# Post-norm attention and mixture of experts: the last groups of the first stage run in an order of their own on each engine

**Profile.** The page is one execution under the profiler, slowest core; times in us unless marked ns, Lnnn a source line. Parts: engine busy times, 40 slices in busy tenths (PEclk is TensorE's granted clock), DMA queues, the critical chain, the costliest instruction groups (busy, mean ns, idle before and its releaser), DMA issues.

```text
span 499.0 us, 11008 instructions
## 1 busy us (share of the span) xinstructions
PE 424.9 (85%) x2710; PEld 340.8 (68%) x2710; DVE 359.8 (72%) x1589; ACT 332.3 (67%) x824; POOL 258.0 (52%) x261
## 2 busy tenths in 40 slices
PE   2578898899999999997978666989999999999930
PEld 0345676788888888886755433757889888889820
DVE  4385678889999999889655460456888888888850
ACT  1445689999999999977785510545676667676610
POOL 2022244326665655656645450035677777777772
PEclk9999999999999999999976897899999999999985
DMA  5421011112221111121111134434433433443200
GB/s 178 156 85 43 23 42 44 42 44 87 75 75 55 59 60 66 65 76 43 45 43 55 65 132 148 118 118 130 127 106 108 123 108 105 116 118 106 81 0 0
DMA packets 28949, 40.80 MB, mean 82 GB/s; under 512 B 5402, under 2 KB 21542, under 8 KB 28762
## 3 DMA queue, kind: packets, MB, share of 16 engines
q1 hardware_dynamic: 21866, 26.43, 18.4%
q0 software_dynamic: 6016, 12.74, 7.3%
q10 hardware_dynamic: 1008, 0.93, 0.6%
HBM read 23.50 MB, written 18.41 MB: 84 GB/s over the span
## 4 chain that ended last, share of the span: by engine, by line
PE 57%; ACT 9%; issue 7%; SPq 6%; DVE 4%; POOL 3%; DMA 1%; POOLq 0%; DVEq 0%; ACTq 0%
PE ps_kv L1200 7%; PE ps_kv L1201 6%; PE ps_y L1035 5%; PE ps_kv L1140 3%; PE ps_kv L1115 3%; PE ps_z L1035 3%; PE ps_y L1210 3%; PE ps_t L1032 2%; PE ps_kv L1116 2%; PE ps_t L1148 2%; ACT yT L935 2%; PE ps_q L1035 2%; PE ps_z L1156 2%; PE ps_y L1211 2%; PE ps_t L1193 2%
## 5 line engine op out<-in xcount | busy, mean ns | idle before, releaser
L502 POOL DMA_INDIRECT out<-xs x92 | 92.6, 1007 | 48.9 <-DVE xs L861 30.8
L474 POOL TENSOR_TENSOR pv<-kv,prob 128x512 f32<-128x512 f32 x51 | 53.9, 1084 | 108.2 <-DVE prob L685 108.2
L1011 ACT ACTIVATE silu<-ps_kv,xs 128x128 f32<-128x128 f32 x184 | 57.6, 364 | 46.7 <-PE ps_kv L1201 45.9
L463 POOL DMA_INDIRECT queue_dram<-x1g,slot x64 | 63.9, 998 | 27.1 <-issue 16.7
L829 DVE SCALAR_TENSOR_TENSOR hid<-ps_kv,xs,silu 128x128 f32<-128x128 f32 x184 | 55.8, 344 | 16.4 <-ACT silu L1011 16.2
L1200 PE MATMUL ps_kv<-wall,xsT 128*128 x184 | 58.0, 398 | 0.6
L1201 PE MATMUL ps_kv<-wall,xsT 128*128 x184 | 55.7, 385 | 0.0
L1201 PEld LDWEIGHTS ps_kv<-wall,xsT 128*128 128x128 f32 x184 | 35.6, 193 | 5.1
L1004 ACT ACTIVATE xsT<-ps_t 128x128 f32<-128x128 f32 x92 | 25.1, 272 | 19.4 <-PE ps_t L1193 19.0
L861 DVE TENSOR_SCALAR xs<-xs,o_mv,o_rs 128x128 f32<-128x128 f32 x92 | 31.8, 349 | 7.7 <-POOL o_rs L497 7.0
L497 POOL TENSOR_TENSOR o_rs<-o_ve,minus_half 128x4 f32<-128x4 f32 x23 | 24.5, 1066 | 24.1 <-DVE o_ve L856 24.0
(11 more groups left out here) (163 smaller groups left out, 1099.0 us busy)
## 6 DMA issues: line engine op xcount, KB each, us to landing
xs<-queue_dram SPq DMA_DIRECT2D x92, 130.0 KB, 2.1
x_both<-in_L_attn_input_feature SPq DMA_DIRECT2D x31, 256.0 KB, 2.9
queue_dram<-pad SPq DMA_DIRECT2D x22, 130.0 KB, 1.9
wall<-in_experts SPq DMA_DIRECT2D x1, 1728.0 KB, 10.9
out<-xs POOLq DMA_INDIRECT x92, 2.5
queue_dram<-x1g,slot POOLq DMA_INDIRECT x64, 2.6
queue_dram<-pad ACTq DMA_DIRECT2D x7, 130.0 KB, 3.3
packed<-in_packed SPq DMA_DIRECT2D x1, 674.5 KB, 4.1
```

Source lines behind the costliest of these rows:

```text
L463: pool.indirect_dma_start(queue_dram, bass.IndirectOffsetOnAxis(ap=slot[:, rg, i:i + 1], axis=0), x1g[:, rg, i], None).then_inc(s_queue[rg ...
L474: ins = pool.tensor_tensor(pv[:, j].rearrange("p g (h d) -> p g h d", h=HEADS), kv[:, G * rg + j:G * rg + j + G, 1].rearrange("p g (h d) - ...
L502: pool.indirect_dma_start(out_rows, bass.IndirectOffsetOnAxis(ap=xs[:, rb, WHERE:WHERE + 1].bitcast(U32), axis=0), xs[:, rb, D:2 * D], Non ...
L1011: ins = act.activation(silu[:, q, k], ps_h[q][:, 2 * k], ACT.Silu, scale=xs[:, rb, SCORE + k:SCORE + k + 1])
```

**Old kernel.**

| | before |
|---|---|
| median of 3 runs | 505.19 us (503.48 to 505.95) |
| profiled execution, own time | 500.83 us |
| its span | 499.0 us |
| mean granted TensorE clock | 0.956 |
| busy: PE, DVE, ACT, POOL | 424.9, 359.8, 332.3, 258.0 us |

**Task.**

```python
def attn(x):
    x = layer_norm(x, g1, b1)
    q, k, v = x @ Wq + bq, x @ Wk + bk, x @ Wv + bv
    out_f = local_attn(windows(q, False), windows(k, False), windows(v, False))[:, :, 1, :]
    out_r = local_attn(windows(q, True), windows(k, True), windows(v, True))[:, :, 1, :]
    out = concatenate([out_f, out_r], axis=2) @ Wfb + bfb
    out = layer_norm(out + x, g2, b2)
    return gelu(out @ Wo + bo)

def ffn(x):
    scores = softmax(xt @ gate_w.T)
    top_scores, sel = top_k(scores, 2)
    # each token, times its score, through its two experts
    h = silu(xe @ w1[e]) * (xe @ w3[e]);  out_routed += h @ w2[e]
    out = (silu(xt @ w1s) * (xt @ w3s)) @ w2s      # the shared expert, every token
    return out + out_routed

x = _layernorm(x + attn(x))
x = _layernorm(x + ffn(x))
```

**Modification.** On every engine the common loop of the first stage stops after step 18. What is left of groups LAST-6 to LAST (10 to 16) is written out call by call, in a list of its own for each engine. The inverse roots of those groups are taken one kind and one group at a time, in six pairs of instructions (end_hub 0 to 5), instead of three kinds at once per step. The shared expert's output of groups LAST-5 to LAST goes to the queries' bank ps_q, which is free by then, instead of ps_z, and the two products of the shared expert and the scatters are split into parts between which other work can stand. Two table loads of ScalarE are placed by hand differently, and the products that only keep TensorE busy write to ps_t1. The helpers that are left out below (y_spread, x1_spread, mark, weigh, turned_y, normal_y, out_of_attention and so on) hold the same instructions as the loop's parts that they replace.

```diff
--- before.py
+++ after.py
@@ -49,6 +49,11 @@
 WORDS = -(-BLOCKS // BATCH)
 EPS_ATTN, EPS_OUT = 1e-6, 1e-5
 EXP_LN = "natural_log_exp_and_others"
+GELU = "gelu_and_others"
+LAST = NG - 1
+LAST_HUBS = NG + 2
+HUB_OF_X1 = {LAST - 3: 0, LAST - 2: 2, LAST - 1: 4, LAST: 5}
+HUB_OF_Y = {LAST - 1: 1, LAST: 3}
 SILU = "silu_and_others"
...
+        end_mv = sb("end_mv", [P, 6, G, 2])
+        end_log = sb("end_log", [P, 6, G])
+        end_rs = sb("end_rs", [P, 6, G])
+        end_nb = sb("end_nb", [P, 6, G])
...
+        def end_hub(n):
+            return LAST_HUBS + n + 1
...
-            over_groups(body, NG + 9)
+            over_groups(body, NG + 2)
...
+            def scatter_part(g, i):
+                pool.wait_ge(s_slot, g)
+                pool.wait_ge(s_meta, g)
+                pool.wait_ge(s_mix, g)
+                for k in range(2 * i, 2 * i + 2):
+                    pool.indirect_dma_start(queue_dram, bass.IndirectOffsetOnAxis(ap=slot[:, g % RING, k:k + 1], axis=0),
+                                            x1g[:, g % RING, k], None).then_inc(s_queue[g % RING], 16)
+            values(LAST)
+            scatter_part(LAST - 6, 0)
+            residual(LAST - 2)
+            scatter_part(LAST - 6, 1)
+            scatter_part(LAST - 5, 0)
+            scatter_part(LAST - 5, 1)
+            residual(LAST - 1)
+            scatter_part(LAST - 4, 0)
+            residual(LAST)
+            scatter_part(LAST - 4, 1)
+            for g in range(LAST - 3, NG):
+                scatter_part(g, 0)
+                scatter_part(g, 1)
...
-            def shared_sum(h, rh):
+            def shared_sum(h, rh, bank=ps_z):
                 apart(dve, done(h, 1))
                 dve.wait_ge(s_shout, done(h, 1))
-                dve.tensor_tensor(x1g[:, rh, :, D:2 * D], ps_z[:], x1g[:, rh, :, 0:D], ALU.add).then_inc(s_mix, 1)
+                dve.tensor_tensor(x1g[:, rh, :, D:2 * D], bank[:], x1g[:, rh, :, 0:D], ALU.add).then_inc(s_mix, 1)
...
-            over_groups(body, NG + 8)
+            over_groups(body, NG + 2)
...
+            def aggregate(n, kind, g):
+                if kind == 1:
+                    dve.wait_ge(s_bn, g + 5)
+                else:
+                    dve.wait_ge(s_obn, g)
+                for i in range(G):
+                    ins = dve.bn_aggr(end_mv[:, n, i], ln_st[:, kind, i])
+                ins.then_inc(s_agg, 1)
+            def means(n):
+                dve.wait_ge(s_agg, end_hub(n))
+                dve.wait_ge(s_rs, end_hub(n))
+                dve.scalar_tensor_tensor(end_nb[:, n], end_mv[:, n, :, 0], -1.0, end_rs[:, n],
+                                         ALU.mult, ALU.mult).then_inc(s_nb, 1)
+            def choose(h):
+                gate_which(h)
+                gate_bit(h)
+                gate_below(h)
...
+            def shared_mix(h):
+                shared_sum(h, h % RING, ps_q)
+            aggregate(0, 2, LAST - 3)
+            y_spread(LAST - 1)
+            aggregate(1, 1, LAST - 1)
+            places(LAST - 5)
+            means(0)
+            means(1)
+            slots(LAST - 5)
+            shared_hidden(LAST - 5)
+            gate_best(LAST - 4)
+            choose(LAST - 4)
+            x1_spread(LAST - 2)
+            aggregate(2, 2, LAST - 2)
+            shared_mix(LAST - 5)
+            mark(LAST - 4)
+            weigh(LAST - 4)
+            means(2)
+            y_spread(LAST)
+            aggregate(3, 1, LAST)
+            shared_hidden(LAST - 4)
+            gate_best(LAST - 3)
+            means(3)
+            choose(LAST - 3)
+            places(LAST - 4)
+            mark(LAST - 3)
+            slots(LAST - 4)
+            x1_spread(LAST - 1)
+            aggregate(4, 2, LAST - 1)
+            shared_mix(LAST - 4)
+            shared_hidden(LAST - 3)
+            weigh(LAST - 3)
+            gate_best(LAST - 2)
+            means(4)
+            choose(LAST - 2)
+            places(LAST - 3)
+            mark(LAST - 2)
+            shared_mix(LAST - 3)
+            x1_spread(LAST)
+            slots(LAST - 3)
+            aggregate(5, 2, LAST)
+            shared_hidden(LAST - 2)
+            weigh(LAST - 2)
+            places(LAST - 2)
+            gate_best(LAST - 1)
+            slots(LAST - 2)
+            means(5)
+            choose(LAST - 1)
+            shared_mix(LAST - 2)
+            mark(LAST - 1)
+            shared_hidden(LAST - 1)
+            places(LAST - 1)
+            slots(LAST - 1)
+            weigh(LAST - 1)
+            shared_mix(LAST - 1)
+            gate_best(LAST)
+            choose(LAST)
+            mark(LAST)
+            shared_hidden(LAST)
+            places(LAST)
+            slots(LAST)
+            weigh(LAST)
+            shared_mix(LAST)
             dve.wait_ge(s_count, 1)
...
-            over_groups(body, NG + 8)
+            over_groups(body, NG + 2)
...
+            def last_roots(n, eps):
+                act.wait_ge(s_agg, end_hub(n))
+                act.activation(end_log[:, n], end_mv[:, n, :, 1], ACT.Ln, bias=eps).then_inc(s_log, 1)
+                act.wait_ge(s_log, end_hub(n))
+                act.activation(end_rs[:, n], end_log[:, n], ACT.Exp, scale=-0.5).then_inc(s_rs, 1)
+            def normal_x1(g):
+                rg = g % RING
+                if g in HUB_OF_X1:
+                    n = HUB_OF_X1[g]
+                    act.wait_ge(s_nb, end_hub(n))
+                    shift, scale = end_nb[:, n], end_rs[:, n]
+                else:
+                    act.wait_ge(s_nb, hub(g + 6))
+                    shift, scale = ln_nb[:, g % 2, 2], ln_rs[:, g % 2, 2]
+                act.wait_ge(s_queue[rg], slot_count(g - RING, rg, 16 * G))
+                for i in range(G):
+                    ins = act.activation(x1g[:, rg, i, 0:D], r3[:, g % 2, i], ACT.Identity, bias=shift[:, i:i + 1],
+                                         scale=scale[:, i:i + 1])
+                ins.then_inc(s_x1, 1)
...
+                ins.then_inc(s_yh, 1)
+            gate_exponentials(LAST - 5)
+            exponentials(LAST)
+            normal_x1(LAST - 4)
+            last_roots(0, eps_out)
+            turned_x1(LAST - 4)
+            turned_y(LAST - 2)
+            last_roots(1, eps_attn)
+            act.preload_act_table_set(GELU)
+            shared_tanh(LAST - 5)
+            gelu(LAST - 2)
+            normal_x1(LAST - 3)
+            normal_y(LAST - 1)
+            attention(LAST)
+            shared_tanh(LAST - 4)
+            act.preload_act_table_set(EXP_LN)
+            gate_exponentials(LAST - 4)
+            last_roots(2, eps_out)
+            turned_x1(LAST - 3)
+            turned_y(LAST - 1)
+            normal_x1(LAST - 2)
+            last_roots(3, eps_attn)
+            gelu(LAST - 1)
+            normal_y(LAST)
+            turned_x1(LAST - 2)
+            shared_tanh(LAST - 3)
+            act.preload_act_table_set(EXP_LN)
+            gate_exponentials(LAST - 3)
+            turned_y(LAST)
+            last_roots(4, eps_out)
+            gelu(LAST)
+            normal_x1(LAST - 1)
+            shared_tanh(LAST - 2)
+            act.preload_act_table_set(EXP_LN)
+            gate_exponentials(LAST - 2)
+            turned_x1(LAST - 1)
+            last_roots(5, eps_out)
+            shared_tanh(LAST - 1)
+            normal_x1(LAST)
+            gate_exponentials(LAST - 1)
+            turned_x1(LAST)
+            shared_tanh(LAST)
+            gate_exponentials(LAST)
             act.preload_act_table_set(SILU)
             act.wait_ge(s_padding, 2)
             act.wait_ge(s_tab, TABLE)
...
-            over_groups(body, NG + 8)
+            over_groups(body, NG + 2)
...
+            def turn_y(g):
+                pe.wait_ge(s_yh, g)
+                pe.wait_ge(s_gz, g - 1)
+                pe.wait_ge(s_mix, LAST - 6)
+                for i in range(G):
+                    mm = pe.transpose(ps_z[:, i], yh[:, g % 2, i], ident)
+                mm.then_inc(s_yt, 1)
...
+            def shared_a(g):
+                pe.wait_ge(s_x1T, g)
+                pe.wait_ge(s_kv, NG)
+                pe.wait_ge(s_shid, g - 1)
+                pe.matmul(ps_sa, wall[:, E, 0], x1T[:, g % 2].rearrange("p g d -> p (g d)"), start=True, stop=True).then_inc(s_shmm, 1)
+            def shared_b(g):
+                pe.matmul(ps_sb, wall[:, E, 1], x1T[:, g % 2].rearrange("p g d -> p (g d)"), start=True, stop=True).then_inc(s_shmm, 1)
+            def shared_out(g):
+                pe.wait_ge(s_shid, g)
+                pe.wait_ge(s_mix, g - 1)
+                pe.wait_ge(s_prod, NG)
+                for i in range(G):
+                    mm = pe.matmul(ps_q[:, i], sh_hT[:, i], wall[:, E, 2], start=True, stop=True, skip_group_check=True)
+                mm.then_inc(s_shout, 1)
+            out_of_attention(LAST - 1)
+            turn_x1(LAST - 4)
+            turn_y(LAST - 2)
+            shared_a(LAST - 5)
+            positions(LAST - 5)
+            output(LAST - 2)
```

(180 more changed lines are left out.)

**After the run.** The kernel now needs 3.5% less time.

| | before | after |
|---|---|---|
| median | 504.47 us | 487.61 us |
| ratio | | 0.9648 (95%: 0.9594 to 0.9703) |
| profiled execution, own time | 500.83 us | 487.67 us |
| span, mean granted clock | 499.0 us, 0.956 | 485.8 us, 0.949 |
| last shared sum begins | 293.56 us | 281.00 us |

The medians differ by 16.9 us, the two traces by 13.2. The ratio leaves out one slow execution of the four after, 491.3 us at a granted clock of 0.916. The second stage, from its first read to the end of the span, takes 194.1 and 193.1 us. So 12.3 of the trace's 13.2 us lie ahead of that read.

What follows compares the result with a forecast made beforehand. The prediction took the last group's chain, with each engine's fixed order, to bound the end of the first stage; 505.2 us less 12 us there, second stage unchanged, gave 493.2 us, range 488 to 501.

Steps and rivals of the forecast that it cites:

- the chain of the last group: End of the first stage: no engine is the limit; the last group's chain, with each engine's fixed order, bounds it.
- about 23 us out of 38: Last group, output of attention (248.95 us) to logits (286.99 us), 38 us: about 23 us are work and hand-overs.
- the saving in the tail: Steps 19 to 24 of the first stage: last shared sum at 282 us instead of 294.25, so 12 us fewer.
- the floor: Rest of the first stage: PE's work at full clock is 40 us, so it ends at 274 us at the earliest.
- 8 us of waits: End of the first stage: some 8 us of waits left over the floor of PE and ACT, last sum at 282 us.
- the last scatter follows the last sum as before: End of the first stage, before: last sum written at 294.25 us, last scatter issued at 299.19, landing 4.5 us later.
- a floor of 281 us: POOL after 241.6 us: 28 scatters of 1.28 us and three sums left, its last estimated at 281 us at the earliest.
- the table loads stay about the same: Moved, not removed: the change keeps the same matrix work and about the same number of table loads.
- The four small roots more: Changed steps of the first stage: the change adds four small roots.
- The sum 505.2 - 12 = 493.2: Whole kernel: 505.2 us less 12 us in the first stage, second stage unchanged, gives 493.2 us.
- The way to slower: Rest of the first stage: lower clock throughout, 22.2 us of work takes 44, sum at 309, total 520 us; slower 0.07.

**Why the prediction was right in its direction and too small in its size.**

The main cause is the order. With the new order alone, the shared output in its old bank and the roots joined, the kernel took 491.1 us against 505.0 before: 13.9 of the 17 us. Apart from two table loads fewer (35 instead of 37, 1.28 us each) no work goes away. What goes away is time in which an engine with fixed order stood before an operand of an older group while one of a younger group was ready. For the last group, from the end of its output of attention to the end of its logits, the traces have 38.0 us before and 23.45 after (253.09 to 276.54). The 14.6 us come from three places: 4.7 us between y and its roots, 5.3 between the GELU and the statistics of the sum, 3.8 between those statistics and their roots; what is left is 0.8 us. The whole tail of the first stage, from the first work of step 19 on TensorE (PE) to the first read of the second stage, went from 70.7 to 56.0 us.

Point by point:

- That no engine is the limit at the end of the first stage, but the chain of the last group, was right. It put the work and the hand-overs of that chain at about 23 us out of 38, and the chain after measures 23.45, but that this fits is luck: ten gaps of 0.4 to 1.9 us in which the next operand stood ready make up some 9 of the 23.45 us, the longest the 1.9 us for which the roots waited for DVE (268.27 to 270.18). The work itself is some 14 us, an estimate from the same rows.
- The step that failed is the saving in the tail: full-clock work of PE to 274 us (the floor) and 8 us of waits on top put the end of the last shared sum at 282 us instead of 294.25, so 12 us fewer. The 8 us were a guess and too many. In the trace it does end at 281.68, but that is luck, as the tail of this execution began 2.5 us later than that of before (236.69 instead of 234.18). From the tail's own start the last sum ends at 60.1 us before and at 45.0 after, 15.1 fewer, so some 5 us of waits are left over the 40 us of work and not 8; up to the first read of the second stage the saving is 14.8 us. With the roots joined in the changed kernel it is 45.9 us to the last sum.
- That the last scatter follows the last sum as before was slightly off. Before, it is issued 4.9 us behind the end of the last sum, after, 6.0. GpSimd (POOL), a floor of 281 us in the prediction, became the last link: from 273.64 us it issues the twelve scatters of groups 14 to 16 at 1.275 us each with no wait for data, up to 287.67. So the end now hangs on the shared sum of group 14, at 272.8 us, and an earlier sum of group 16 would bring nothing by itself. The Trainium skill, "DMA: Bandwidth & Descriptors", section "Issuing engine by pattern", puts indirect DMAs on GPSIMD; all 64 scatters are issued there in this kernel.
- That the table loads stay about the same was right: 35 instead of 37 in the kernel, and loads of 1.28 us still stand in the chain. The four small roots more did not come: ScalarE (ACT) has 69 instructions for logarithms and roots in both. The Trainium skill, "ScalarE activation tables: per-element evaluation and per-set limits", section "What a function is on this engine", gives 1283 ns for one table load; the trace agrees with 1.28 us.
- The sum 505.2 - 12 = 493.2, with 488 as the lower end, had a second term at nothing. The saving was counted in one trace and taken from the median of others. The profiled execution of before took 500.83 us, 3.6 less than the 504.47 of the comparison, at a granted clock of 0.956, while 42 executions of the same kernel have a median clock of 0.94. The profiled execution after took 487.67 us, just its median. The 16.9 us are thus 14.8 in the tail (12 were forecast) and 0.9 in the second stage, less the 2.5 by which this tail began later, and 3.7 by which the old kernel usually runs slower than its trace shows. With 14.8 for 12 alone the sum would have come to 490.4 us, inside the range. The other terms are differences between executions in parts that the change leaves alone, or at the old kernel's usual clock, and how they divide is not shown.
- The way to slower, that the lower clock holds for the whole rest, did not come: the stretch from 254 to 274 us has 0.91 instead of 0.66. In the old tail PE idles in front of the positions and logits (3.24 us up to 281 us, 1.3 up to 255), and half-speed stretches follow, in which a product of the shared expert takes 1.9 us for its two parts instead of 1.0. The new order closes most of the gaps; one of 1.44 us is left up to 267.9 us, and its stretch from 269 to 274 us has 0.66.

How far is the clock a cause of its own? With idle products in PE's gaps and the old order, the kernel took 500.75 us against 505.04, ratio 0.9933, and its executions had clocks of 0.954 to 0.969. So about 4 us of the median go with the clock of the whole execution, and they are of the size of the 3.7 us above. That they are lost in the tail is not shown: with the idle products the tail in the trace was 70.8 us long, where the two traces of the old kernel have 70.7 and 72.7. With the shared output alone in its other bank and the old order, the stretch from 254 to 274 us even had the full clock, and the tail was 70.5 us long; with the new order it was 56.0, at 0.91. So a higher clock in that stretch does not make the tail short. The clock may be a second, smaller part of the gain of the median: whether the new order takes those 4 us too was not isolated. The Trainium skill, "TensorE: Matmul & The Clock Gate", section "HAM oscillation — how this bites in real kernels", tells of kernels whose PE falls back to the lower clock in its idle gaps. The traces agree in part, with 0.50 between 259 and 264 us before, behind gaps of 1.3 and 1.4 us, and 1.00 in the same stretch after:

```profile
259.00:264.00 5.00, 4.60 (x22) 3.48 (x22) 1.96 (x14) 2.88 (x4) 0.00 (x0) 0.50 0.08 27
...
259.00:264.00 5.00, 4.56 (x40) 3.87 (x39) 4.79 (x32) 4.91 (x9) 2.08 (x3) 1.00 0.09 28
```

(The first line is before, the second after.) But in the trace of the old order with the bank alone changed, gaps of 1.3 and 1.4 us stand in a stretch that keeps 1.00.

The bank is a second cause, once the order is new. With the shared output alone put back in ps_z the new order took 490.5 us, and PE waited 2.8 us for that bank; against 487.6 us this is 2.9 us, in intervals that overlap. In the traces it is more: the two with the new order and ps_z have tails of 60.9 and 61.1 us, the two with ps_q 56.0 and 56.9. Of the 14.8 us of the tail the order alone gives 9.6 and the bank under it the rest. In the old order the bank alone brought a ratio of 0.9932, and its tail in the trace was as long as before, so no gain in the tail shows without the new order. The split roots bring nothing that is measured: joined again in the changed kernel, 486.2 us and a ratio of 0.9668 to before, against 0.9648.

What stays open: how the gain divides over the engines' orders, and what the split products and scatters and the two table loads fewer bring by themselves, which no run takes apart from the order. The four lists depend on one another (PE's new list puts the logits of group 13 ahead of the output layer of group 15, ACT's old one has the GELU of 15 ahead of the turned x1 of 13, so the two would wait for each other), and one engine's order alone was not tried.

**What to carry to other kernels.**

When a software pipeline runs out, its step order keeps the waits of the full loop with no work left to hide them: follow the last unit of work through the timeline, and add up the time from "operand ready" to "instruction starts" at each hop; here an order made for the tail took a chain of 38.0 us to 23.45, of which some 9 are still such waits. Then look at what becomes last: here twelve serial scatters. Measure a stage from its own first instruction: the same steps ahead of this tail ended anywhere from 233.1 to 236.7 us. And take a saving read from a trace off that trace's own execution, beside its granted clock; here the median lay 3.6 us above it.

**What was not expected of the hardware.**

The executions of one kernel spread by 1.5% (499.3 to 506.6 us in 42, on two chips), and on each chip the time goes with the mean granted clock of TensorE (0.930 to 0.956 over both). About 30 idle products of 0.25 us in the gaps of PE, which do nothing for the result, made the kernel 4 us faster in its median, though not its tail in the trace. They did not hold the clock at full speed: stretches at half speed still came, at 264 and 281 us.
